# One normalisation a step on ScalarE, GpSimd's step 1 reordered, a load held back, and the last output product in column halves, in an eight-core adapter and paged-attention kernel

## The diff under test

Head 0 of the probabilities of steps 1 to 6, and head 3 of step 0, are normalised by ScalarE in place of GpSimd; heads keep their own semaphore for each engine. In step 1 GpSimd makes the low parts of the first output weights ahead of the inverse root of the next queries, and the low part of the cached values behind the last two normalisations; in the rotations before step 0 one gather of cached rows moves behind the low part of the first values. The load queue waits for the key and value weights of the second group before it starts the third group's. The last output product is made in two column halves in the two banks of the scores, instead of being summed into the bank of the others; VectorE adds the sum of the first seven groups to the kept first layer beforehand, then each half when it is there.

```diff
 
             return (ps_kv if p == LAST and half == 1 else ps_pv)[:, columns], columns
 
+        def last_out(half):
+
+            return ps_scores[:, half, 0:HID // 2]
+
         def turn_bank(p, c):
 
             if p == LAST:
 
                 return (ps_scores[:, 0, :], ps_scores[:, 1, :], ps_turn[0], ps_turn[1], ps_q)[c]
             return ps_turn[c % 2]
+
+
+        def act_normed(n):
+            return sum(len(ACT_NORMS.get(step, ())) for step in range(n + 1))
+
+        def pool_normed(n):
+            return QPG * (n + 1) - act_normed(n)
 
 
 
...
         shifted = sem("shifted")
         exp_done = sem("exp_done")
         inv_done = sem("inv_done")
-        normed = sem("normed")
+        normed_pool = sem("normed_pool")
+        normed_act = sem("normed_act")
         p_turned = sem("p_turned")
         pT_hi_done = sem("pT_hi_done")
         pT_lo_done = sem("pT_lo_done")
...
         oT_hi_done = sem("oT_hi_done")
         oT_lo_done = sem("oT_lo_done")
         out_done = sem("out_done")
+        out_summed = sem("out_summed")
         out_ready = sem("out_ready")
 
         POOL_MADE = 7
...
 
             sp.wait_ge(wq_loaded[0], 16)
             load_w(1)
+
+            sp.wait_ge(wkv_loaded[1], 16)
             load_w(2)
             load_wo(0)
             load_w(3)
...
             def normalise(n, h):
                 pool.wait_ge(inv_done, QPG * n + h + 1)
                 row = probs[:, n % 2, h, :]
-                pool.tensor_scalar(row, row, row_inv[:, n % 2, h:h + 1], 1.0, ALU.mult, ALU.mult).then_inc(normed, 1)
+                pool.tensor_scalar(row, row, row_inv[:, n % 2, h:h + 1], 1.0, ALU.mult, ALU.mult).then_inc(normed_pool, 1)
 
             def rope_sum_k(m):
                 pool.wait_ge(k_terms, m + 1)
...
                 inverse_rms_k(0)
                 inverse_rms_q(0, 0)
                 cached_v_high(0)
-                gather_kv(1, range(0, 1))
                 inverse_rms_q(0, 1)
                 cached_v_low(0)
+                gather_kv(1, range(0, 1))
 
             def first_scores():
 
...
                 gather_kv(1, range(2, 3))
                 inverse_rms_q(1, 0)
                 gather_kv(1, range(3, CC))
-                normalise(0, 3)
                 rope_sum_q(1, 1)
                 inverse_rms_q(1, 1)
                 gather_kt(0, 0)
...
                     return
                 if cur:
                     gather_kt(n, 0)
-                if cur:
-                    normalise(n, 0)
                 if nxt:
                     inverse_rms_k(m)
                 if n > 1:
...
                     cached_v_high(n)
                 if nxt and m > 0:
                     rope_sum_q(m, 0)
+                if n == 1:
+
+                    for h in range(WO_DVE, QPG):
+                        wo_low(0, h)
                 if nxt:
                     inverse_rms_q(m)
-                if cur:
+                if cur and n > 1:
                     cached_v_low(n)
-                    if n == 1:
-                        for h in range(WO_DVE, QPG):
-                            wo_low(0, h)
+                if cur:
                     normalise(n, 2)
                     normalise(n, 3)
+                if n == 1:
+                    cached_v_low(1)
                 if cur:
                     gather_kt(n, 1 + WO_POOL)
                 if m + 1 < GROUPS:
...
                 row = probs[:, n % 2, h, :]
                 act.activation(row, row, ACT.Exp, bias=lowest[:, n % 2, h:h + 1], scale=-1.0,
                                accum_out=row_sum[:, n % 2, h:h + 1]).then_inc(exp_done, 1)
+
+            def normalise(n, h):
+                act.wait_ge(inv_done, QPG * n + h + 1)
+                row = probs[:, n % 2, h, :]
+                act.activation(row, row, ACT.Copy, scale=row_inv[:, n % 2, h:h + 1]).then_inc(normed_act, 1)
 
             def probs_high(p, c):
                 act.wait_ge(p_turned, KC * p + c + 1)
...
                 queries_high(1, 0)
                 exponent(0, 3)
                 square_q(1, 1)
+                normalise(0, 3)
 
             def outputs_high(p):
                 if p >= 1:
...
                         queries_high(1, 1)
                     else:
                         wo_high(p, 2)
+                if cur:
+                    normalise(n, 0)
                 if nxt:
                     square_q(m, 0)
                 if cur:
...
             def last_values():
                 for c in range(KC):
                     probs_low(LAST, c)
+
+                dve.wait_ge(y_kept, 1)
+                dve.wait_ge(out_done, LAST)
+                dve.tensor_tensor(out_sb[:, :], ps_out[:, :], out_sb[:, :], ALU.add).then_inc(out_summed, 1)
                 for h in range(WO_DVE):
                     wo_low(LAST, h)
                 outputs_low(LAST)
-
-                dve.wait_ge(y_kept, 1)
-                dve.wait_ge(out_done, GROUPS)
+                dve.wait_ge(out_summed, 1)
                 for j in range(2):
                     half = slice(j * HID // 2, (j + 1) * HID // 2)
-                    dve.tensor_tensor(out_sb[:, half], ps_out[:, half], out_sb[:, half], ALU.add).then_inc(out_ready, 1)
+                    dve.wait_ge(out_done, GROUPS + j)
+                    dve.tensor_tensor(out_sb[:, half], last_out(j), out_sb[:, half], ALU.add).then_inc(out_ready, 1)
 
             def step(n, cur, prev, nxt):
                 m, p = n + 1, n - 1
...
 
             def turn_probs(p, c):
                 if c == 0:
-                    pe.wait_ge(normed, QPG * (p + 1))
+                    pe.wait_ge(normed_pool, pool_normed(p))
+                    pe.wait_ge(normed_act, act_normed(p))
                 if p > 0 and c == (2 if p == LAST else 0):
 
                     pe.wait_ge(pT_lo_done, KC * p)
...
                         pe.wait_ge(wo_lo_pool, WO_POOL * p + h - WO_DVE + 1)
                     pe.matmul(ps_out[:, :], oT_hi[:, h, :], wo_lo[:, h, :], start=(p == 0 and h == 0), stop=False)
                     pe.matmul(ps_out[:, :], oT_hi[:, h, :], wo_hi[:, h, :], start=False, stop=False)
-                pe.wait_ge(oT_lo_done, p + (O_PIECES if p == LAST else 1))
+                pe.wait_ge(oT_lo_done, p + 1)
                 for h in range(QPG):
                     last = pe.matmul(ps_out[:, :], oT_lo[:, h, :], wo_hi[:, h, :], start=False,
-                                     stop=(p == GROUPS - 1 and h == QPG - 1))
+                                     stop=(p == LAST - 1 and h == QPG - 1))
+                last.then_inc(out_done, 1)
+
+            def project_out_last(half):
+
+                columns = slice(half * HID // 2, (half + 1) * HID // 2)
+                if half == 0:
+                    pe.wait_ge(wo_lo_dve, WO_DVE * GROUPS)
+                for h in range(QPG):
+                    if half == 0 and h % HPO == 0:
+                        pe.wait_ge(oT_hi_done, O_PIECES * LAST + h // HPO + 1)
+                    if half == 0 and h >= WO_DVE:
+                        pe.wait_ge(wo_lo_pool, WO_POOL * LAST + h - WO_DVE + 1)
+                    pe.matmul(last_out(half), oT_hi[:, h, :], wo_lo[:, h, columns], start=(h == 0), stop=False)
+                    pe.matmul(last_out(half), oT_hi[:, h, :], wo_hi[:, h, columns], start=False, stop=False)
+                if half == 0:
+                    pe.wait_ge(oT_lo_done, LAST + O_PIECES)
+                for h in range(QPG):
+                    last = pe.matmul(last_out(half), oT_lo[:, h, :], wo_hi[:, h, columns], start=False, stop=(h == QPG - 1))
                 last.then_inc(out_done, 1)
 
             def turn_y():
...
 
                     for c in range(KC):
                         times_v(LAST, c, half)
-                project_out(LAST)
+                for half in range(2):
+                    project_out_last(half)
 
             def step(n, cur, prev, nxt):
                 m, p = n + 1, n - 1
...
 NATIVE = 3
 WQ_DVE = 2
 
+ACT_NORMS = {0: (3,), **{step: (0,) for step in range(1, LAST)}}
 KT_GATHERS = {0: (1,), 1: (1, 1), 2: (0, 1)}
 KT_AHEAD = 5
 Y_HALF = HC // 2 * SEQ
```

More of the change, by code:

```diff
@@ L536, in step @@
                     rope_sum_q(m, 0)
+                if n == 1:
+                    for h in range(WO_DVE, QPG):
+                        wo_low(0, h)
                 if nxt:
                     inverse_rms_q(m)
+                if cur and n > 1:
+                    cached_v_low(n)
                 if cur:
-                    cached_v_low(n)
-                    if n == 1:
-                        for h in range(WO_DVE, QPG):
-                            wo_low(0, h)
                     normalise(n, 2)
                     normalise(n, 3)
+                if n == 1:
+                    cached_v_low(1)
                 if cur:
```

## What the kernel has to compute

```python
def adapter(x, weight, adapter_ids):            # first layer: one of 16 adapters a sequence
    return einsum('bij,bkj->bik', x, weight[adapter_ids])

def attention(x, Wq, Wk, Wv, Wo, q_norm_w, k_norm_w, k_cache, v_cache, block_table, cache_seqlens):
    # x (8, 128, 512); 32 query heads, 8 key heads of 128; 16 pages of 32 cached keys
    q = rope(rmsnorm(x @ Wq.T, q_norm_w), pos)
    k = rope(rmsnorm(x @ Wk.T, k_norm_w), pos)
    v = x @ Wv.T
    k_all = concatenate([k_cache[block_table], k], axis=1)      # 512 cached + 128 new keys
    v_all = concatenate([v_cache[block_table], v], axis=1)
    scores = einsum('bqhd,bkhd->bhqk', q, repeat(k_all, 4)) * SCALE
    probs = softmax(where(valid, scores, -1e30), axis=-1)
    return einsum('bse,de->bsd', einsum('bhqk,bkhd->bqhd', probs, repeat(v_all, 4)), Wo)

x = x + adapter(x, L0_weight, itok_B_1_14)
x = x + attention(x, ..., itok_Bx16_0_63, itok_B_207_1644)
```

## Baseline

| | before |
|---|---|
| time, median of 3 runs | 168.1 us (166.84 to 169.29) |
| the profiled execution | 166.98 us; span of its slowest core 165.2 us (cores 163.0 to 165.2) |
| granted TensorE clock, by core | 0.997 to 1.0 |
| PE busy | 157.6 us (95%), x924 |
| DVE / ACT / POOL busy | 122.7 (74%) / 108.2 (65%) / 131.2 us (79%) |
| POOL normalisation, 128x640 | x32, 34.0 us, mean 1063 ns |
| ACT exponent, 128x640 | x32, 26.6 us, mean 832 ns |
| chain that ended last | PE 71%, POOL 13%, DVE 5%, DMA 5%, ACT 3% |
| HBM | 175 GB/s over the span |

### Profiler output for the unedited kernel

The page is one execution under the profiler, slowest core; times in us unless marked ns, Lnnn a source line. Parts: engine busy times, 40 slices in busy tenths (PEclk is TensorE's granted clock), DMA queues, the critical chain, the costliest instruction groups (busy, mean ns, idle before and its releaser), DMA issues.

```text
span 165.2 us, 2832 instructions; the slowest of 8 cores (163.0 to 165.2 us)
## 1 busy us (share of the span) xinstructions
PE 157.6 (95%) x924; PEld 136.3 (83%) x924; DVE 122.7 (74%) x291; ACT 108.2 (65%) x294; POOL 131.2 (79%) x152
## 2 busy tenths in 40 slices
PE   6989989999996999999999999999999999999992
PEld 2388879789974899889998998899889998987891
DVE  3631575876779579688869996999889997688741
ACT  3120455556599578687859775986788766896540
POOL 6772287998979999999699989998989899992060
PEclk9999999999999999999999999999999999999999
DMA  2889999999999652639998648060005200340001
GB/s 33 278 225 295 251 239 307 356 321 326 330 326 268 167 228 63 254 102 267 296 290 325 254 107 276 4 226 28 0 0 165 93 0 0 95 167 0 0 0 64
DMA packets 12932, 29.02 MB, mean 176 GB/s; under 512 B 884, under 2 KB 5750, under 8 KB 11894
## 3 DMA queue, kind: packets, MB, share of 16 engines
q1 hardware_dynamic: 10706, 22.55, 43.4%
q0 software_dynamic: 1680, 5.77, 10.8%
q10 hardware_dynamic: 532, 0.53, 1.1%
HBM read 27.53 MB, written 1.31 MB: 175 GB/s over the span
## 4 chain that ended last, share of the span: by engine, by line
PE 71%; POOL 13%; DVE 5%; DMA 5%; ACT 3%; issue 2%; DVEq 0%; POOLq 0%
PE ps_late L1171 6%; PE ps_early L1226 5%; PE ps_early L1253 5%; PE ps_out L1297 4%; PE ps_early L1246 4%; PE ps_early L1247 4%; PE ps_out L1293 4%; PE ps_out L1294 4%; PE ps_scores L1127 4%; PE ps_scores L1122 4%; PE ps_scores L1135 4%; PE ps_scores L1088 4%; DMA probs<-adapter_w_t,adapter_at 4%; PE ps_turn L1226 3%; PE ps_late L1180 3%; PE ps_late L1179 3%
## 5 line engine op out<-in xcount | busy, mean ns | idle before, releaser
L411 POOL TENSOR_SCALAR probs<-probs,row_inv 128x640 f32<-128x640 f32 x32 | 34.0, 1063 | 3.3 <-DVE row_inv L847 3.0
L577 ACT ACTIVATE probs<-probs,lowest 128x640 f32<-128x640 f32 x32 | 26.6, 832 | 10.1 <-DVE lowest L839 10.1
L839 DVE CUSTOM_DVE_ANT_0 probs<-ps_scores,mask,rstd 128x640 f32<-128x640 f32 x28 | 24.6, 879 | 10.2 <-PE ps_scores L1135 10.1
L405 POOL TENSOR_TENSOR wo_lo<-wo_raw,wo_hi 128x512 fp32r<-128x512 f32 x16 | 20.6, 1297 | 10.8 <-ACT wo_hi L572 10.8
L1171 PE MATMUL ps_late<-w_raw,yT 128*128 128x256 f32 x96 | 22.6, 379 | 0.1
L572 ACT ACTIVATE wo_hi<-wo_raw 128x512 fp32r<-128x512 f32 x32 | 19.0, 634 | 4.2 <-PE ps_out L1297 4.2
L1171 PEld LDWEIGHTS ps_late<-w_raw,yT 128*128 128x128 f32 x96 | 17.6, 189 | 2.2 <-issue 0.3
L851 DVE TENSOR_TENSOR pT_lo<-ps_early,pT_hi 128x512 fp32r<-128x512 f32 x22 | 15.2, 690 | 3.9 <-ACT pT_hi L585 3.7
L825 DVE TENSOR_TENSOR wo_lo<-wo_raw,wo_hi 128x512 fp32r<-128x512 f32 x16 | 15.2, 965 | 1.2 <-ACT wo_hi L572 1.2
L400 POOL TENSOR_TENSOR w_lo<-w_raw,w_hi 128x512 fp32r<-128x512 f32 x10 | 14.9, 1507 | 0.0
L436 POOL TENSOR_TENSOR rstd<-mean_sq,minus_half 128x1 f32<-128x1 f32 (+2 forms) x18 | 13.5, 752 | 1.5
(11 more groups left out here) (177 smaller groups left out, 435.6 us busy)
## 6 DMA issues: line engine op xcount, KB each, us to landing
wo_raw<-out_w_t SPq DMA_DIRECT2D x8, 1024.0 KB, 9.1
w_raw<-qkv_w_t SPq DMA_DIRECT2D x7, 1024.0 KB, 11.0
w_raw<-qkv_w_t SPq DMA_DIRECT2D x8, 512.0 KB, 7.7
kt_turned<-kt_raw SPq DMA_DIRECT2D x1, 1024.0 KB, 4.7
w_raw<-qkv_w_t ACTq DMA_DIRECT2D x1, 512.0 KB
w_raw<-qkv_w_t POOLq DMA_DIRECT2D x1, 512.0 KB
probs<-x_t SPq DMA_DIRECT2D x1, 256.0 KB, 3.8
out<-out_sb SPq DMA_DIRECT2D x2, 128.0 KB, 1.8
```

Of the source, the lines that this page charges most:

```text
L405: pool.tensor_tensor(wo_lo[:, h, :], wo_raw[:, g % 2, h, :], wo_hi[:, h, :].bitcast(F32), ALU.subtract).then_inc(wo_lo_pool, 1)
L411: pool.tensor_scalar(row, row, row_inv[:, n % 2, h:h + 1], 1.0, ALU.mult, ALU.mult).then_inc(normed, 1)
L577: act.activation(row, row, ACT.Exp, bias=lowest[:, n % 2, h:h + 1], scale=-1.0, accum_out=row_sum[:, n % 2, h:h + 1]).then_inc(exp_done, 1)
L839: dve.tensor_tensor_reduce(probs[:, s, h, :].rearrange("p (j k) -> p j k", j=2), score_banks(n, h)[:, :, 0:KHALF], mask[:, :].rearrange("p ...
```

## Measured

Slower: a run takes 0.93% more time than it did.

| | before | after |
|---|---|---|
| time, median of 42 runs each | 168.26 us (165.77 to 172.06) | 168.95 us (167.29 to 185.09) |
| ratio, 95% interval | | 1.0093 [1.0067, 1.0119] |
| PE busy in the profile | 157.6 us | 157.8 us |
| DVE / ACT / POOL busy | 122.7 / 108.2 / 131.2 us | 127.3 / 113.4 / 125.8 us |

The account below looks back on a forecast made before the run. The prediction took TensorE to bound the kernel, busy 157.6 of 165.2 us. It summed 168.1 - 1.4 (both step 1 waits) - 0.2 (smaller upstream waits), all else 0, to 166.5 us, between 165.0 and 168.0.

Parts of the forecast that it names:

- TensorE bounds the kernel: Whole kernel: TensorE busy 157.6 of 165.2 us at full granted clock; only where it stands still can time be won.
- step 1 gains 1.6 us: Step 1: GpSimd's low output weights at 47.7 to 50.2; both waits, 1.4 us, go; smaller upstream ones may give 0.2.
- GpSimd would end its low query weights in time: After step 1's waits: weights done at 58.7, TensorE's first such product at 59.15; with 1.4 us less ahead, just in time.
- nothing else in step 2 would change: Steps 2 to 6: TensorE's stream has next to no gaps; only ScalarE's added pass is priced, at 0.
- the pass on ScalarE is hidden in its idle time: Steps 2 to 6: ScalarE's added pass, about 0.8 us a step, meets 0.9 us of idle time a step: 0.
- holding back the third load costs nothing: Weights: third load held back some 2 us, lands later but is asked for only at 35 us: 0.
- the tail is even: Tail: a stall of some 0.5 us, about as much won back by moved addition and store: 0, give or take 0.3.
- My strongest way to slower: Six steps: ScalarE's pass outlasts its idle time, stopping TensorE 0.4 us in each, with the tail's stall on top: 169.0 us.

## Looking back

### Why the prediction was wrong

I had forecast 166.5 us, between 165.0 and 168.0; the median was 168.95 us, and the ratio to the kernel before 1.0093. Below, "step 1" is TensorE's stretch from its first transposition of probabilities to the last four products of the first output product, "step 2" from there to the same place of the second.

The main cause of the slower time is GpSimd's new order in step 1. It sets GpSimd's low parts of the first output weights beside VectorE's low parts of the same weights. Both subtract one SBUF tensor from another, and VectorE's are held up while GpSimd works: in step 1 two of them took 3.48 us in place of 1.28, and in step 2 one took 2.98 us in place of 0.94, on all eight cores. Step 2 of TensorE grew from 17.52 to 19.95 us. With that order put back in the changed kernel it was 17.52 us again; with that order alone put into the kernel before, step 2 was 18.94 us and the kernel slower by 0.78% (ratio 1.0078, 95% interval 1.0034 to 1.0121), against 0.93% for the whole change. The further 1.0 us of step 2 comes from the normalisations moved to ScalarE, and only under that order.

The Trainium skill, page "SBUF — State Buffer", section "Who interferes with whom", says that a VectorE instruction with two SBUF inputs contends with a GpSimd instruction that reads SBUF; the page's section "Summary: rules for kernel authors" adds that the second to come is fully blocked until the first has finished. By the traces that holds for the pair of step 1: each of VectorE's two ended 0.55 us after the GpSimd instruction that had begun before it, and a VectorE instruction with one input in PSUM kept its 0.69 us beside GpSimd's work. It does not hold for how long: in step 2 VectorE was blocked through four GpSimd instructions in a row, from 62.43 to about the end of the last of them at 64.88. Nor does every GpSimd instruction that reads SBUF do it: beside GpSimd's inverse root of 128x4 elements, 1.02 us long and begun 0.12 us earlier, VectorE's subtraction kept 0.68 us in the kernel before.

Point by point:

- That TensorE bounds the kernel and that only its waits can be won: right. From step 2's end to the seventh output product it took 83.22 us before and 83.10 after, with less work on GpSimd.
- That step 1 gains 1.6 us, since the low parts would be done before TensorE asks: mis-sized. It gained 1.06 us (17.12 to 16.06). The waits of 1.4 us on GpSimd were gone, but one of 0.9 us on VectorE's own low parts took their place. Not all of the gain was the order's: with the order put back alone, step 1 took 16.57 us. With GpSimd made to wait until VectorE's pair was done, step 1 took 15.55 us: the 1.6 us were there to be had, but not with both engines on such work at once.
- That GpSimd would end its low query weights in time, "as GpSimd too ends earlier": this step failed. On the core compared (number 6) GpSimd ended them at 58.30 us in place of 56.92, while TensorE asked 1.05 us sooner, so 0.96 us was given back at the fourth chunk of those weights. I had counted GpSimd's own work, one normalisation less, and not what it waits for. VectorE's minimum of the last head stood behind the blocked pair (49.39 in place of 47.75 us), the exponent and inverse sum behind that, and GpSimd stood idle 0.99 us for them. GpSimd's own second low part was held up too, 1.73 us in place of 1.28.
- That nothing else in step 2 would change, which the sum put at nothing without a reason: failed, and the larger part. VectorE's second low part of that step, at 2.98 us, delayed the low probabilities behind it, and TensorE waited 1.05 us. With GpSimd paused until VectorE had its turn, the instruction took 1.22 us and step 2 was 1.34 us shorter, on every core. I priced GpSimd's and VectorE's work as if each ran alone, though the trace of the kernel before already showed instructions of one kind at two lengths: GpSimd's normalisation took 0.8 us or 1.23 us by what VectorE did beside it.
- That the pass on ScalarE is hidden in its idle time: right from step 3 on. On the core compared the idle time ahead of its squares in step 3 fell from 1.01 to 0.29 us, and no step grew. Under the new order it is not harmless in step 2: with all normalisations on GpSimd that step took 18.95 us, with head 0 on ScalarE 19.95. With the old order it took 17.52 us with the passes.
- That holding back the third load costs nothing: not settled. With the load let go the ratio was 1.0071 (1.0036 to 1.0107), not told apart from the change's 1.0093. But on 3 of 40 cores of the profiles with it held, TensorE waited 2.1 to 3.1 us for just those weights, and on none of 24 without; on one of the three, step 1 took 20.2 us in place of 16.1, as the granted clock fell to 0.60 behind the wait. On one of the 24 it waited 4.0 us for the second group's query weights, against 1.65 us at most with the load held. How often either sets the slowest core stays open.
- That the tail is even: right. It took 10.57 us before and 10.64 after. The stall of the first half for late weights and high outputs is there, about 0.5 us as forecast: on core 6 its eight first products took 1.43 us and those of the second half 0.97. The earlier addition and store are there too.
- My strongest way to slower, ScalarE's late high parts of the probabilities stopping TensorE in six steps, did not happen; nothing is lost from step 3 on.

The medians of the cores show 1.3 us (128.44 to 129.75 from the first transposition of the probabilities to the end, all of it in steps 1 and 2) of the 1.6 us by which the time grew. The rest is not explained; it lies within what the interval allows (1.1 to 2.0 us).

### What to carry to other kernels

Before work is moved on GpSimd, lay its new place beside VectorE's timeline: if VectorE then runs instructions with both inputs in SBUF while GpSimd reads large tensors there, price VectorE's at its blocked length, and everything that stands behind it in its order. If the same instruction shows two lengths in a profile (0.94 and 1.65 us here), find out which neighbour makes it so before you move that neighbour. When an engine is said to "end sooner", check that what it waits for comes sooner too.

### What the runs showed of the hardware

VectorE's subtraction of two 128x512 tensors in SBUF took 0.68 us at its shortest, and mostly 0.94, 1.2, 1.65, 1.8, 2.0 or 3.0 us by where it fell beside GpSimd's. How long it is blocked is not set by the one GpSimd instruction that it meets. In step 2 of the kernel before it began 0.90 us into one, was let in when that ended, and GpSimd's next took 1.23 us in place of 0.81. In the changed kernel it began 0.64 us into the same one, and GpSimd's next three went ahead of it. Each length was the same on all eight cores. Nor does the earlier start in the profile decide: with the new order alone in the kernel before, VectorE's began 0.12 us ahead of GpSimd's and yet took 1.98 us, while GpSimd's kept its 1.30. What decides wasn't tested.
